# A sequence layer with routed experts: the order of GpSimd's three jobs in a step of the first phase

**Profiler page.** How to read it: one execution, slowest core, us unless ns; L and a number is a source line. 1 busy time by engine, 2 the same in 40 slices (tenths; PEclk the granted TensorE clock), 3 DMA queues, 4 the chain that set the end, 5 groups by cost and what they waited for, 6 DMA issues and landing times.

```text
span 361.3 us, 9089 instructions
## 1 busy us (share of the span) xinstructions
PE 327.8 (91%) x2566; PEld 299.3 (83%) x2566; DVE 255.1 (71%) x1004; ACT 194.5 (54%) x548; POOL 213.7 (59%) x235
## 2 busy tenths in 40 slices
PE   4889889999999999988799999999999999999900
PEld 3468778889888888888678999999999999999900
DVE  4988995989989898954766666666666446677720
ACT  2124445546474645565435577777766666666500
POOL 2012135576777767566547388878777774776780
PEclk9999989999999999999999999999999999999965
DMA  5939992122221111122289899999761126664010
GB/s 153 291 107 308 292 320 80 48 93 91 94 91 46 48 49 63 48 73 84 77 242 262 284 272 317 293 301 284 203 186 39 53 80 172 185 185 125 32 44 7
DMA packets 42291, 54.38 MB, mean 151 GB/s; under 512 B 5579, under 2 KB 29989, under 8 KB 42245
## 3 DMA queue, kind: packets, MB, share of 16 engines
q1 hardware_dynamic: 35460, 36.80, 36.3%
q0 software_dynamic: 6416, 16.88, 13.4%
q10 hardware_dynamic: 368, 0.13, 0.1%
HBM read 33.28 MB, written 20.50 MB: 149 GB/s over the span
## 4 chain that ended last, share of the span: by engine, by line
PE 80%; DVE 8%; ACT 3%; issue 3%; POOL 2%; DMA 1%; POOLq 0%; ACTq 0%; DVEq 0%
PE bank L691 19%; PE bank L667 19%; PE bank L578 8%; PE bank L565 6%; PE bank L495 4%; PE bank L496 4%; PE bank L579 3%; PE bank L510 3%; PE bank L511 3%; PE bank L535 3%; PE bank L522 2%; PE bank L486 2%; POOL out_dram L780 1%; PE bank L651 1%; PE bank L513 1%
## 5 line engine op out<-in xcount | busy, mean ns | idle before, releaser
L760 POOL DMA_INDIRECT slot_rows<-pay,sidx x64 | 68.0, 1062 | 31.8 <-issue 16.2
L891 ACT ACTIVATE hid<-bank,wb 128x128 f32<-128x128 f32 x256 | 73.0, 368 | 24.2 <-PE bank L667 20.5
L691 PE MATMUL bank<-w2all,hid 128*128 (+1 forms) x624 | 82.9, 276 | 0.1
L691 PEld LDWEIGHTS bank<-w2all,hid 128*128 128x128 f32 x624 | 75.9, 192 | 1.0 <-issue 0.8
L780 POOL DMA_INDIRECT out_dram<-pay x64 | 63.2, 987 | 18.3 <-issue 13.8
L667 PE MATMUL bank<-x1T,wb 128*128 128x128 f32 x512 | 67.8, 276 | 0.3 <-ACT x1T L878 0.3
L667 PEld LDWEIGHTS bank<-x1T,wb 128*128 128x128 f32 x512 | 62.3, 192 | 0.5 <-issue 0.5
L751 POOL TENSOR_TENSOR rstd<-ve,half 128x4 f32<-128x4 f32 x16 | 17.6, 1099 | 62.9 <-DVE nm L1008 62.9
L578 PE MATMUL bank<-s,hsb 128*128 128x128 f32 x256 | 41.1, 283 | 2.9 <-ACT hsb L842 2.3
L578 PEld LDWEIGHTS bank<-s,hsb 128*128 128x128 f32 x256 | 34.2, 191 | 6.4 <-ACT hsb L842 4.6
L1352 DVE SCALAR_TENSOR_TENSOR pay<-bank,pay 128x128 f32<-128x128 f32 (+1 forms) x51 | 17.8, 349 | 26.9 <-PE bank L691 26.2
(11 more groups left out here) (202 smaller groups left out, 615.7 us busy)
## 6 DMA issues: line engine op xcount, KB each, us to landing
wb<-pair_weights SPq DMA_DIRECT2D x64, 258.0 KB, 3.6
pay<-slot_rows SPq DMA_DIRECT2D x37, 136.0 KB
xg<-in_L_attn_u_dram SPq DMA_DIRECT2D x16, 256.0 KB, 4.6
pair_weights<-wall SPq DMA_DIRECT2D x2, 903.0 KB, 7.6
pair_weights<-wall SPq DMA_DIRECT2D x2, 774.0 KB, 11.6
pair_weights<-wall SPq DMA_DIRECT2D x2, 645.0 KB, 10.0
pair_weights<-wall SPq DMA_DIRECT2D x2, 516.0 KB, 8.7
wall<-in_L_ffn_rw_dram SPq DMA_DIRECT2D x8, 128.0 KB
```

Source lines behind the costliest of these rows:

```text
L691: last = mm(ps_y[v][:, k * P:(k + 1) * P], hid[v][:, k, b, :], w, start=b == 0, stop=b == HB - 1)
L760: pool.indirect_dma_start(rows_d, bass.IndirectOffsetOnAxis(ap=sidx[:, t:t + 1], axis=0), row(t).bitcast(I32), None).then_inc(scattered if ...
L891: last = act.activation(hid[v][:, k, b, :], ps_h[v][k][:, b * P:(b + 1) * P], ACT.Gelu, bias=w[:, HID + b:HID + b + 1])
```

**Timings so far.**

| what | value |
| --- | --- |
| time, median of 3 runs | 363.1 us (362.8 to 363.64) |
| time of the profiled execution | 363.06 us |
| its span in the profile | 361.3 us |
| TensorE busy | 327.8 us, 91% |
| VectorE busy | 255.1 us, 71% |
| GpSimd busy | 213.7 us, 59% |
| ScalarE busy | 194.5 us, 54% |
| GpSimd's 64 transfers to the table | 68.0 us, mean 1062 ns |
| GpSimd's 16 inverse roots | 17.6 us, mean 1099 ns |

**Task.**

```python
x = L0_attn_u                                            # (32, 256, 128)
x = _layernorm(x + _L0_attn_ref(x, a_params, B_w, C_w, D))
x = _layernorm(x + _L0_ffn_ref(x, router_w, ..., rb2))

# _L0_attn_ref
Bu = einsum('bsd,nd->bsn', u, B_w)
h_new = real(ifft(lambdas * fft(h))) + bu_t              # scan over the 256 rows
y = einsum('sbn,dn->bsd', hs, C_w) + D * u

# _L0_ffn_ref
weights = the two largest of softmax(flat @ router_w + router_b), elsewhere 0
shared_out = gelu(flat @ sw1 + sb1) @ sw2 + sb2
expert_out = einsum('teh,ehd->ted', gelu(einsum('td,edh->teh', flat, rw1) + rb1), rw2) + rb2
return shared_out + einsum('ted,te->td', expert_out, weights)
```

**Change tried.** In a step GpSimd did the transfers of group i - 7, then the root of group i - 1, then the share of the sums of group i + 1. Now the root comes first, then the transfers, then the share. The waits of each job stay as they are.

```diff
             for i in STEPS:
+                if group(i, 1) is not None:
+                    inverse_root(i - 1)
                 if group(i, LAG + 1) is not None:
                     scatter(i - LAG - 1)
-                if group(i, 1) is not None:
-                    inverse_root(i - 1)
                 if group(i, -1) is not None and i + 1 >= FRONT:
                     skipped(i + 1)
```

**Forecast.** The prediction took TensorE to bound the first phase; nothing is removed and the late group of transfers is absorbed by waits, so the sum is about 0. It forecast 363.2 us, range 361.8 to 364.8.

**Effect.** Run time went up by 1.4%.

The changed kernel took 368.03 us (median of 4 runs, 367.1 to 368.88) against 362.95 us before; the ratio is 1.0135, interval 1.0109 to 1.016. It is slower by about 5 us, and outside the range of the prediction. The profiled execution took 367.42 us with a span of 365.5 us, 4.2 us more than the span of before.

What follows compares the result with a forecast made beforehand.

Steps and rivals of the forecast that it cites:

- TensorE bounds the steady steps: First phase, stretch from 120 to 130 us: TensorE busy 10.00 of 10.00 us at full clock, so it bounds the kernel.
- GpSimd has room: Steady steps: GpSimd is busy 6.27 of 10.00 us and idles 2.58 us before the next root.
- the root can't start earlier: Steady step: VectorE's moments release the next root only at 130.01, whatever GpSimd work is put behind it.
- the group of transfers left over at the end of the phase: End of first phase: one more transfer group behind the last root, absorbed by waits of 2.47 and 2.58 us; about 0.
- moving the share by about 5 us delays nobody: Steady steps: group i + 1's share of the sums is read only two steps later, so its move delays nobody.
- the strongest way to a longer time: Share beside VectorE's moments before the root: some 0.2 us lost in each of ten steps, giving 365 us; slower had 0.27.

**Why the prediction was wrong.**

The main cause: with the share of the sums behind the transfers, this GpSimd operation falls in each second step beside a small VectorE operation of the router's choice, holds it for 1.32 us (0.22 to 1.54 us), and TensorE, which takes the bins that come of this choice (the pair of experts of each row), waits for them. It waits in four more places than before, 5.6 - 2.0 = 3.6 us more in all; the span grew by 4.2 us. From the start of the product in front to that of the bins on TensorE went 0.81 us before and 1.79 after in one pair of steps (106.78 to 107.59, 107.25 to 109.04), and over the four pairs 4.15 us more, of the 4.19 us by which these grew. This is more than the waits, because without a wait the rows of the two products overlap (before, the one in front ended at 107.74). With the share alone put back behind the root, and the rest of the change kept, the kernel took 363.13 us, against 363.29 us before; with the share alone moved in the kernel before, 367.79 us. That settles it in both directions. The waits for the bins go with it: 2.0 us in one place with the share put back, 6.1 in five with it alone moved.

The median of the changed kernel grew by 5.1 us, 0.9 more than the profiled span. Two of its four runs were longer than the profiled one, at a lower clock (last section); why isn't shown.

- The prediction said that TensorE bounds the steady steps, that GpSimd has room and that the root can't start earlier, as it waits for VectorE. This was right: with root first and the transfers a step later, but the share in its old place, the kernel took 363.13 us, as before.
- It said that the group of transfers left over at the end of the phase is absorbed by waits. This was right too: the transfers of a later group still waited for VectorE, 1.84 us instead of 2.58 us, and the 363.13 us with the share put back contain the same late group.
- It said that moving the share by about 5 us delays nobody, since its result is read only two steps later, and so put the change at 0 us. This is the step that failed: the move costs the 4.2 us. It asked who reads the result and not who runs beside the operation while it is under way. The rows on VectorE of the kernel before had the price: the product that gives the rows' places in the table (line 1112, 224 numbers a partition) took 1.47 us while the share ran, and takes 0.39 us without it.
- As the strongest way to a longer time, 365 us, it named a collision with VectorE, but the wrong one: 0.2 us in each of ten steps, beside the moments that release the root. In the first step of a pair the share does lie there (118.72 to 120.00, the root at 120.19), and the root came on time: 8.69 us behind the one before it, and 8.63 us where zeros were written in place of the share. The hold came in the second step, some 5 us ahead of the root, in the router's choice. It was about 1.3 us long, in four steps, and went to TensorE through the bins and not through the root.

Why the same hold was free before: there it fell on the product of line 1112, and writing zeros in place of the share took that hold away (1.47 to 0.39 us) without any gain, 363.16 us. In the new place the slack is short: before, the bins were done at 107.13 us (106.74 + 0.39) and TensorE took them at 107.59, 0.46 us later. A hold of 1.32 us leaves 0.86 us a pair, and TensorE's recorded wait in this pair is 0.83. With only half the share in the new place the operations of the choice lost 0.91 us, TensorE waited 0.35 and the kernel took 365.22 us.

The Trainium skill, page "SBUF — State Buffer", section "Who interferes with whom", states that a VectorE instruction with two inputs in SBUF contends with a GpSimd instruction that reads SBUF, and not with one that only writes it. The runs agree: small operations on two SBUF tensors were held for the share's length (0.22 to 1.54 us), and a product of two SBUF tensors beside the zeros that GpSimd only wrote took its usual 0.68 us. The zeros are also shorter than the share (0.54 against 1.28 us), and no run here has GpSimd write for as long as the share takes.

**What to carry to other kernels.**

When an instruction is moved in time on one engine, look up what the engine that it can hold (here GpSimd's work holds VectorE's) does in the new stretch, and in the old one: a hold shows as an instruction that is longer than its own kind elsewhere (minimum against maximum of one line), not as a wait. A hold is cheap where the held chain has slack and dear ahead of the engine that sets the time, so an order that looks arbitrary may be keeping one operation out of another's way. A result that is read late says nothing about the harm that is done while it is made.

**What the runs showed of the hardware.**

- The hold lasted as long as the GpSimd product: an operation of 0.22 us ended 0.09 us behind a product of 1.28 us that ran beside it, whichever of two small operations it met (1.54 us in one line, 1.57 us in another). The held row began first, by 0.17 and 0.20 us, so which of two rows begins first doesn't tell which is held. One operation, beside the product of half the size, lost 0.39 us and ended inside it.
- Halving a GpSimd product doesn't halve it: 128x512 numbers took 1.28 us and 128x256 took 0.73 to 0.77.
- Of the four runs of the changed kernel the two longer ones (368.65 and 368.88 us) had a mean granted clock of 0.967, the others (367.1 and 367.42 us) 0.978 and 0.977. In the profile the clock was 0.91 from 170 to 180 us, on the mean between its two levels (1.2 and 2.4 GHz), after TensorE had been busy for 9.24 of the 10 us before that and 7.21 of the 10 earlier. The kernel with the share alone put back had 0.83 in that stretch, and took 363.09 us in that run, so such a dip doesn't make the loss. Whether the gaps bring the clock down was not tried.
